# Two graph layers on 100,000 nodes: dense banks seeded with the bias, one joint power, and an attention stage in another order

## What was changed

In the dense stage each half's bank of y no longer begins with a product that writes the bias: VectorE (half 0) and ScalarE (half 1) copy the centred bias into the bank once x1 has been read from it, and the products add to it. The moments of x and of x1, three groups apart, lie side by side; one power on GpSimd gives both inverse deviations, and GpSimd works out both shifts.

```diff
-                    if runs(i, 4, G):
-                        g, c = i - 4, (b - 4) % U
-                        dve.wait_ge(r1_ready, g + 1)
-                        after(dve, n1_ready, g - 1)
-                        nc.vector.scalar_tensor_tensor(nb1[c % 2][:], mv1[c % 2][:, :, 0], -1.0, r1[c % 2][:],
-                                                       ALU.mult, ALU.mult).then_inc(nb1_ready, 1)
...
-                    if runs(i, 1, G):
-                        g, c = i - 1, (b - 1) % U
-                        dve.wait_ge(r0_ready, g + 1)
-                        after(dve, n0_ready, g - 1)
-                        nc.vector.scalar_tensor_tensor(nb0[c % 2][:], mv0[c % 2][:, :, 0], -1.0, r0[c % 2][:],
-                                                       ALU.mult, ALU.mult).then_inc(nb0_ready, 1)
+                            if h == 0:
+                                dve.wait_ge(x1_half[0], g + 1)
+                                nc.vector.tensor_copy(bank_tiles(0), bias_tiles).then_inc(seeded[0], 1)
...
-                            last = nc.vector.bn_aggr(mv1[c % 2][:, t, :], bs1[:, t, :])
+                            last = nc.vector.bn_aggr(mv[b % 2][:, 1, t, :], bs1[:, t, :])
...
-                            last = nc.vector.bn_aggr(mv0[b % 2][:, t, :], bs0[:, t, :])
+                            last = nc.vector.bn_aggr(mv[b % 2][:, 0, t, :], bs0[:, t, :])
...
-                def inv_sd(to, var, i, n, s, add):
-
-                    nc.gpsimd.tensor_tensor(ve[:, n, :], var, add[:, 0:T], ALU.add).then_inc(ve_ready, 1)
-                    pool.wait_ge(ve_ready, ve_count(i, n))
-                    nc.gpsimd.tensor_tensor(to, ve[:, n, :], neg_half[:, 0:T], ALU.pow).then_inc(s, 1)
-
...
-                    if runs(i, 3, G):
-                        g, c = i - 3, (b - 3) % U
-                        pool.wait_ge(ssq_ready, 2 * g + 2)
-                        after(pool, x1_half[1], g - 1)
-                        after(pool, ry_ready, g)
-                        inv_sd(ry[c % 2][:], ssq[c % 2][:], i, 0, ry_ready, eps_d)
...
-                    if runs(i, 3, G):
-                        g, c = i - 3, (b - 3) % U
-                        pool.wait_ge(x1_moments, g + 1)
-                        after(pool, n1_ready, g - 1)
-                        after(pool, r1_ready, g)
-                        inv_sd(r1[c % 2][:], mv1[c % 2][:, :, 1], i, 1, r1_ready, eps)
-                    if runs(i, 0, G):
-                        pool.wait_ge(x_moments, i + 1)
-                        after(pool, n0_ready, i - 1)
-                        after(pool, r0_ready, i)
-                        inv_sd(r0[b % 2][:], mv0[b % 2][:, :, 1], i, 2, r0_ready, eps)
+                    if runs(i, 2, G):
+                        g, c = i - 2, (b - 2) % U
+                        pool.wait_ge(ssq_ready, 2 * g + 2)
+                        after(pool, x1_half[1], g - 1)
+                        after(pool, ry_ready, g)
+                        nc.gpsimd.tensor_tensor(vy[:], ssq[c % 2][:], eps_d[:], ALU.add).then_inc(vy_ready, 1)
+                        pool.wait_ge(vy_ready, g + 1)
+                        nc.gpsimd.tensor_tensor(ry[c % 2][:], vy[:], neg_half[:, 0:T], ALU.pow).then_inc(ry_ready, 1)
+                    if runs(i, 0, G + 3):
+                        q = b % 2
+                        after(pool, x_moments, min(i + 1, G))
+                        after(pool, x1_moments, i - 2)
+                        after(pool, n0_ready, min(i - 1, G))
+                        after(pool, n1_ready, i - 4)
+                        after(pool, r01_ready, i)
+                        nc.gpsimd.tensor_tensor(ve[:], mv[q][:, :, :, 1], eps[:].rearrange("p (n t) -> p n t", n=2), ALU.add
+                                                ).then_inc(ve_ready, 1)
+                        after(pool, nb01_ready, i)
+                        nc.gpsimd.tensor_tensor(negm[:], mv[q][:, :, :, 0], neg_one[:].rearrange("p (n t) -> p n t", n=2), ALU.mult
+                                                ).then_inc(ve_ready, 1)
+                        pool.wait_ge(ve_ready, 2 * i + 2)
+                        nc.gpsimd.tensor_tensor(r01[q][:], ve[:], neg_half[:].rearrange("p (n t) -> p n t", n=2), ALU.pow
+                                                ).then_inc(r01_ready, 1)
+                        pool.wait_ge(r01_ready, i + 1)
+                        nc.gpsimd.tensor_tensor(nb01[q][:], negm[:], r01[q][:], ALU.mult).then_inc(nb01_ready, 1)
...
-                        act.wait_ge(nb1_ready, g + 1)
+                        act.wait_ge(nb01_ready, g + 4)
...
-                                                        bias=nb1[c % 2][:, t:t + 1], scale=r1[c % 2][:, t:t + 1])
+                                                        bias=nb01[q][:, 1, t:t + 1], scale=r01[q][:, 1, t:t + 1])
...
+                    if runs(i, 3, G):
+                        g = i - 3
+                        act.wait_ge(x1_half[1], g + 1)
+                        nc.scalar.activation(bank_tiles(1), bias_tiles, ACT.Copy).then_inc(seeded[1], 1)
...
                             last = nc.scalar.activation(nd[c][:, t, 0, :], xg[c][:, t, :], ACT.Relu,
-                                                        bias=nb0[c % 2][:, t:t + 1], scale=r0[c % 2][:, t:t + 1])
+                                                        bias=nb01[q][:, 0, t:t + 1], scale=r01[q][:, 0, t:t + 1])
...
-                            after(pe, x1_half[h], g)
-                            nc.tensor.matmul(ps_y[h][:], ones3[:], bias_yc[:].rearrange("r t d -> r (t d)"),
-                                             start=True, stop=False)
+                            if isinstance(g, int) and g == 0:
+                                nc.tensor.matmul(ps_y[h][:], ones3[:], bias_yc[:].rearrange("r t d -> r (t d)"),
+                                                 start=True, stop=False)
+                            else:
+                                pe.wait_ge(seeded[h], g)
                             pe.wait_ge(h0t_ready, 2 * g + h + 1)
                             for t in range(HT):
                                 o = ps_y[h][:, t * D:(t + 1) * D]
                                 for k in range(K):
                                     last = nc.tensor.matmul(o, h0t[c % 2][:, h * HT + t, k, :], w_sum[:, k, :],
-                                                            start=False, stop=t == HT - 1 and k == K - 1)
+                                                            start=False, stop=t == HT - 1 and k == K - 1,
+                                                            skip_group_check=not (isinstance(g, int) and g == 0))
```

```diff
-                    def copy_stage(s, q):
-                        nc.gpsimd.tensor_copy(stage[q][:], span(flat(index), s * 4 * Q, 4 * Q)).then_inc(staged, 1)
-
-                    copy_stage(0, 0)
-
-                    def gather(q, b, c, fix_one):
-                        if not fix_one:
-                            nc.gpsimd.indirect_dma_start(
-                                hs[q][:, c, :], None, halves,
-                                bass.IndirectOffsetOnAxis(stage[q][:, 4 * c:4 * c + 1], 0)).then_inc(hs_got[q], 16)
+                    def edge_index(c, n):
+
+                        return flat(index)[:, 4 * c + n:4 * c + n + 1]
+
+                    def gather_source(i, q, c):
+                        nc.gpsimd.indirect_dma_start(
+                            hs[q][:, c, :], None, halves,
+                            bass.IndirectOffsetOnAxis(edge_index(Q * i + c, 0), 0)).then_inc(hs_got[q], 16)
+
+                    def gather_node(i, b, c):
                         nc.gpsimd.indirect_dma_start(
                             nd[b][:, c, :, :].rearrange("p n d -> p (n d)"), None, nodes,
-                            bass.IndirectOffsetOnAxis(stage[q][:, 4 * c + 1:4 * c + 2], 0)).then_inc(nd_got[b], 16)
+                            bass.IndirectOffsetOnAxis(edge_index(Q * i + c, 1), 0)).then_inc(nd_got[b], 16)
 
                     def step(i, b):
+                        q = b % 2
+                        if runs(i, 0, S + 1):
+                            after(pool, x1_ready, i - U + 1)
+                            after(pool, diff_ready, i - 1)
+                            gather_node(i, b, 0)
+                        if runs(i, 0, S):
+                            gather_source(i, q, 0)
+                        if runs(i, 5, S + 1):
+                            g, r = i - 5, (b - 5) % 2
+                            pool.wait_ge(vx_ready, g + 1)
+                            after(pool, nbx_ready, g - 1)
+                            nc.gpsimd.tensor_tensor(rx[r][:], vx[r][:], neg_half[:, 0:Q], ALU.pow).then_inc(rx_ready, 1)
+                        if runs(i, 0, S):
+                            gather_node(i, b, 1)
+                            gather_source(i, q, 1)
+                            gather_node(i, b, 2)
                         if runs(i, 3, S + 1):
```

(142 more changed lines are left out.)

60 lines of the change are left out of this document (22 added, 38 removed).

## The computation

```python
h = jnp.maximum(_layernorm(x, axis=-1), 0.0)
x = x + L0_gnn_ref(h, edge_index, ...)        # attention layer, then a layer norm with gamma and beta
h = jnp.maximum(_layernorm(x, axis=-1), 0.0)
x = x + L1_gnn_ref(h, edge_index, ...)        # two graph convolutions and a PReLU

# L0: every node has a loop to itself, and 25,000 edges come on top (x is 100000 x 256, 4 heads of 64)
h = (x @ W).reshape(n, H, C)
e = leaky_relu(al_src[src] + al_dst[dst], 0.2)
ee = jnp.exp(e - segment_max(e, dst)[dst])
alpha = ee / (segment_sum(ee, dst)[dst] + 1e-16)
out = segment_sum(h[src] * alpha[:, :, None], dst).reshape(n, H * C) + bias_gat
y = out + x @ W_res + b_res
return gamma * (y - mu) * rsqrt(var + LN_EPS) + beta

# L1, twice: z = segment_sum((z @ W)[src] * dis[src] * dis[dst], dst) + b, with loops; then
z = jnp.where(z >= 0, z, prelu_a[None, :] * z)
```

## Where the time went without the edit

| what | before |
|---|---|
| time, median of 3 runs | 4035.53 us (4026.21 to 4038.87) |
| profiled execution, its own time | 4029.92 us |
| profiled execution, span | 4028.2 us |
| busy PE / PEld / DVE / ACT / POOL | 80% / 55% / 77% / 58% / 76% |
| DMA, mean | 218 GB/s |

### Its profile

How to read it: one execution, slowest core, us unless ns; L and a number is a source line. 1 busy time by engine, 2 the same in 40 slices (tenths; PEclk the granted TensorE clock), 3 DMA queues, 4 the chain that set the end, 5 groups by cost and what they waited for, 6 DMA issues and landing times. The chain is left out here.

```text
span 4028.2 us, 66639 instructions
## 1 busy us (share of the span) xinstructions
PE 3225.7 (80%) x14600; PEld 2221.6 (55%) x14600; DVE 3110.5 (77%) x9165; ACT 2355.6 (58%) x6104; POOL 3078.9 (76%) x3513
## 2 busy tenths in 40 slices
PE   4999999999999999999999487777878300177777
PEld 2666666666666666666666366666666200044444
DVE  5888888888888888888888477777777655577776
ACT  2888887887888887878787255555555433211010
POOL 4888888888888888888888366666666377677777
PEclk9999999999999999999999788888888655588888
DMA  3666666666666666666666345555555388777775
GB/s 119 241 239 240 235 237 232 235 242 242 240 240 235 238 241 243 240 227 239 241 235 230 95 156 184 167 184 173 177 174 173 140 282 280 246 253 248 248 243 193
DMA packets 243886, 878.65 MB, mean 218 GB/s; under 512 B 51561, under 2 KB 55499, under 8 KB 218712
## 3 DMA queue, kind: packets, MB, share of 16 engines
q1 hardware_dynamic: 177592, 726.01, 50.4%
q0 software_dynamic: 66208, 151.80, 12.2%
HBM read 312.76 MB, written 568.62 MB: 219 GB/s over the span
## 5 line engine op out<-in xcount | busy, mean ns | idle before, releaser
L789 PE MATMUL ps_y<-w_ya,h0t 128*128 128x256 f32 x3136 | 788.9, 395 | 0.0
L767 PE MATMUL ps_z<-h1t,w 128*128 128x512 f32 x1568 | 705.9, 593 | 0.0
L789 PEld LDWEIGHTS ps_y<-w_ya,h0t 128*128 128x128 f32 x3136 | 568.4, 191 | 152.3 <-issue 89.8
L700 ACT ACTIVATE n<-x,nb,r 128x256 f32<-128x256 f32 x784 | 406.6, 589 | 259.4 <-DVE nb L542 259.3
L554 DVE SCALAR_TENSOR_TENSOR x<-ps_y,ry,nd 128x256 f32<-128x256 f32 x784 | 325.2, 477 | 272.7 <-POOL ry L622 270.3
L654 POOL TENSOR_TENSOR nd<-xg,beta_b 128x512 f32<-128x512 f32 x392 | 490.6, 1273 | 46.3 <-DMA xg<-in_x 46.3
L717 ACT ACTIVATE nd<-xg,nb,r 128x256 f32<-128x256 f32 x784 | 406.8, 590 | 140.5 <-DVE nb L562 140.4
L767 PEld LDWEIGHTS ps_z<-h1t,w 128*128 128x128 f32 x1568 | 283.0, 191 | 281.5 <-issue 281.5
L622 POOL TENSOR_TENSOR r<-ve,neg_half 128x4 f32<-128x4 f32 x392 | 402.6, 1027 | 30.7
L1390 PE MATMUL ps_de<-w_all,ht 128*128 128x256 f32 x784 | 273.6, 525 | 163.7 <-ACT msg L1308 163.7
L1301 ACT ACTIVATE ht<-ps_te 128x512 f32<-128x512 f32 x196 | 106.6, 595 | 401.8 <-PE ps_te L1381 401.8
(11 more groups left out here) (297 smaller groups left out, 7466.5 us busy)
## 6 DMA issues: line engine op xcount, KB each, us to landing
nodes<-nd SPq DMA_DIRECT2D x196, 1024.0 KB, 4.1
xg<-in_x SPq DMA_DIRECT2D x196, 512.0 KB, 6.5
rows<-n SPq DMA_DIRECT2D x196, 512.0 KB, 4.9
out_x<-og SPq DMA_DIRECT2D x196, 512.0 KB, 6.6
partial<-acc SPq DMA_DIRECT2D x49, 544.0 KB
x_slots<-x1e SPq DMA_DIRECT2D x49, 512.0 KB, 2.6
rows<-n1e SPq DMA_DIRECT2D x49, 512.0 KB, 4.6
h1own<-rows SPq DMA_DIRECT2D x49, 512.0 KB, 5.6
```

What stands on the lines that cost most here:

```text
L700: last = nc.scalar.activation(n1[c][:, t, 0:D], x1[c][:, t, :], ACT.Relu, bias=nb1[c % 2][:, t:t + 1], scale=r1[c % 2][:, t:t + 1])
L767: last = nc.tensor.matmul(ps_z[m][:], w_12[:, k, m * P:(m + 1) * P], h1t[c % 2][:, k, :, :].rearrange("p t n -> p (t n)"), start=k == 0, s ...
L789: last = nc.tensor.matmul(o, h0t[c % 2][:, h * HT + t, k, :], w_sum[:, k, :], start=False, stop=t == HT - 1 and k == K - 1)
```

## Timing with the edit

New time over old: 1.0806, so slower.

The kernel after takes 4363.25 us (median of 4 runs, 4349.54 to 4365.32) against 4037.2 us before (4026.21 to 4039.17): a ratio of 1.0806 with an interval from 1.0777 to 1.0836. Its profiled span is 4362.1 us, 333.9 us longer than the 4028.2 us before.

The account below looks back on a forecast made before the run. It took TensorE to bound the dense stage and no engine to be full in attention. Gains of about 100 us (dense) and 155 us (attention) took 4035 us less 255 to about 3780 us, between 3700 and 3910.

Parts of the forecast that it names:

- TensorE for the limit of the dense stage: Dense stage: TensorE is the limit, busy 260.7 of 266 us, with GpSimd (232.9) and VectorE (230.0) following.
- the 0.77 us of bias products a group: Dense stage: two bias products of 384 ns leave TensorE; 0.5 us a group gained, about 100 us over 196 groups.
- priced it by GpSimd's load: Dense stage, GpSimd: one of three powers a group goes, the joint one has twice the elements, so load hardly falls.
- strongest way to a slower end: Dense stage: late seeds and the joint power cost 1.5 us a group, no attention gain, 4330 us; slower has chance 0.08.
- VectorE's 4.26 us of waiting for gathered rows: Attention stage: VectorE stands still 4.26 us before the edge difference; the change lets most gathers go ahead of the power.
- what VectorE and TensorE carry, 15 to 15.5 us: Attention stage: block falls to about 14 us, with new joints 15 or 15.5; 3.2 us in each of 49 blocks.
- The 18.4 us from which the prediction counted: Attention stage: a block's period before the change, taken from one normalising product to the next.
- It left the third stage as it was: Third stage, after dense and attention: it stays, with no gain or loss counted.

## Afterwards

### Why the prediction was wrong

The main cause of the loss is the joint power with its shifts on GpSimd in the dense stage. With powers and shifts put back as they were, and all the rest of the change kept, the kernel took 4088.2 us instead of 4363.3, and a dense group 10.98 us instead of 12.31 (10.94 before the change). That takes back 268 of the 275 us by which the dense stage had grown. The attention stage, in its new order, had grown by another 59 us.

- **The prediction took TensorE for the limit of the dense stage, and of the 0.77 us of bias products a group it expected to gain 0.5.** This step failed. With the seeds in place of the bias products, and powers and shifts as before, TensorE's busy time fell from 260.7 to 240.7 us in a stretch of 266 us, and the group took 10.98 us against 10.94. The ring that lasted 11 us was that of VectorE and GpSimd: in that kernel VectorE was busy for 229 us and waited 33.6 us for GpSimd's power for y, 262.7 of the 266. The same wait of 33.6 us stood in the trace before the change, beside a TensorE that looked full: a round of this ring took 8.28 us on VectorE, from x1 to the last moments, and 2.67 us until GpSimd's powers let the next x1 start. The Trainium skill warns of this reading ("Trainium Kernel Development and Optimization", Performance Expectations): matmul busy time says little about how close a kernel is to roofline, because matmuls are pipelined. This case's trace agrees that busy time misled, since 20 us of it came off and no time; it does not show that pipelining is the reason.

- **It saw that the joint power has twice the elements, and priced it by GpSimd's load, which hardly falls.** As a load that was right: GpSimd was busy 9.6 us a group before (232.9 us in 24.3 groups) and 9.3 us after (201.8 us in 21.6). The step that failed was to price it as a load, with nothing for the time that others wait for it. From the moments to the shift there had been one power of 1.03 us on GpSimd and a small operation on VectorE; now there are four operations in a row, with a power of 1.64 us, 2.4 us in all, which must wait for the moments of x and of x1 alike, and the power for y stood ahead of them and waited for the squares. Round the ring of shift, normalisation, turning, products for y, squares, power for y and joint power the trace after shows 11.9 us at the full clock; about a third of the rounds took 13.1 to 13.3 us, which gives the mean of 12.31. With the joint power kept and the power for y moved behind it the group took 11.94 us: short, the power for the moments of x1 had run while VectorE was still making those of x, and joined it starts only behind both, so that 3.8 us instead of 2.7 lay between the last moments and the next x1. With short powers and the power for y ahead the group took 11.06 us. So the joint power with its shifts is worth about 1 us a group at either place of the power for y, and moving that power alone wins only 0.37 of the 1.37 us.

- **Its strongest way to a slower end (slower had a chance of 0.08) was that the seeds come late and the joint power holds both normalisations back, at 1.5 us a group.** Half of this was the truth: the group grew by 1.37 us. What waited was the normalisation of x1 (ScalarE stood 567 us for its shift over the kernel), hardly that of x (33 us). The seeds had no part in it. With the seeds taken out and the joint power kept the group took 12.72 us, longer than with them.

- **In attention it let VectorE's 4.26 us of waiting for gathered rows go, and the block fall to what VectorE and TensorE carry, 15 to 15.5 us.** The wait went, and the block grew from 17.9 to 19.1 us. (The 18.4 us from which the prediction counted was one block; the mean was 17.9, so even its own sum was about 0.5 us a block too large.) The step that failed was again to replace a chain by loads. The power for y now stood behind five gathers that start only when an old x1 frees its buffer; ScalarE's copies stood behind the messages, and TensorE, which waited for them, did the products for y late and at half the clock. Putting back TensorE's and ScalarE's orders gave 18.25 us, and moving GpSimd's power for y ahead of all but two of the eight gathers as well gave 17.01 us. Putting back TensorE's order alone gave 19.15 us although the granted clock rose from about 0.74 to 0.85, so the low clock was not the cause by itself. Even 17.0 us is far from 15: from one block's logits to the next stand the softmax and part of the messages (5.1 us), the messages' products (5.3 us) and y's products (6.7 us) in a row, while VectorE is busy for 14 us (82% to 83% of the 17).

- **It left the third stage as it was.** It stayed: from its first sum to the end 808.3 us against 809.0.

What stays open: the joint power and the shifts that moved to GpSimd with it were not separated. Nor is it known whether the seeds could gain anything: in the kernel with short powers and the power for y ahead VectorE's wait for that power was down to 2.0 us in 266, but one shift on VectorE had grown from 0.18 to 1.14 us beside a wide addition on GpSimd. Which of the halves, the early denominators or the written-out loops cost or saved anything in attention was not separated either; together with the orders put back they leave a block 0.9 us shorter than before the change.

### What to carry to other kernels

In a software pipeline of in-order engines, price a moved operation by the ring it stands in, not by the load of its engine: write the ring down from one operation to its next occurrence in the timeline, with each wait behind an unrelated operation in some engine's order, and look for a second ring of nearly the same length before counting a gain on the fullest engine. Joining two small operations whose inputs come at different times makes the earlier result wait for the later input; where a result is waited for, count that wait before the saved load. When gathers are moved ahead of a small operation that others wait for, count how many of them stand before it and what starts the first.

### What the runs showed of the hardware

- A power on GpSimd took 1.03 us for 4 elements a partition and 1.64 us for 8. An estimate from these two is 0.15 us an element and 0.4 us to start, so joining two powers of 4 saves about 0.4 us of load and adds 0.6 us to the way of each.
- The power for y in attention took 1.97 us (median) before the change and 1.04 us after it. Before, it ran at the same time as VectorE's addition for x1 (2651.26 and 2651.14 us in the trace); after, it ran beside small operations or an idle VectorE. The Trainium skill ("GPSIMD Engine Reference", 1. Specifications) says that GpSimd shares its SBUF interfaces with VectorE and contends with VectorE instructions that read two SBUF inputs; this trace agrees, with 0.9 us. The other way round, VectorE's shift of x, 4 elements a partition, took 0.84 us in the dense stage before the change, beside GpSimd's wide addition (it ended at 1504.86 us, the addition at 1504.84). It took 0.18 us with the seeds kept and powers and shifts put back, where it came at the end of the addition: that is what paid for the seed of 0.70 us on VectorE.
- In the attention stage after the change TensorE stood still for 2.94 us up to 2917.50 us. Its granted clock was 1.00 until 2918.2 us and 0.50 (1.2 GHz) from 2919 to 2935, although after another wait of 2.44 us it was busy without a break from 2922 us on; four products for y took 2.13 us instead of 1.16.
